# Causal attention and experts on one core: diagonal units dealt among full ones, maxima rows sent before a load, narrow value products paired

**Trace summary.** How to read it: one execution, slowest core, us unless ns; L and a number is a source line. 1 busy time by engine, 2 the same in 40 slices (tenths; PEclk the granted TensorE clock), 3 DMA queues, 4 the chain that set the end, 5 groups by cost and what they waited for, 6 DMA issues and landing times. The chain is left out here.

```text
span 3345.8 us, 61280 instructions
## 1 busy us (share of the span) xinstructions
PE 3040.3 (91%) x19520; PEld 1974.7 (59%) x19520; DVE 2471.4 (74%) x4286; ACT 1498.0 (45%) x1975; POOL 528.4 (16%) x684
## 2 busy tenths in 40 slices
PE   6756998998999989989989999599999999999999
PEld 5643444444444444444444443488888888888888
DVE  6857776777787778677877784577777777777776
ACT  2221565665666566566666667222222322222221
POOL 5650011101110111011101111511121111111110
PEclk9975797888898899688998999799999999999999
DMA  5873011111111121112011201201100011001000
GB/s 181 292 248 95 24 49 49 34 44 51 53 35 45 50 53 36 38 49 60 25 50 48 60 8 42 89 26 32 40 26 27 26 31 29 26 28 42 28 7 13
DMA packets 186190, 183.15 MB, mean 55 GB/s; under 512 B 32176, under 2 KB 131888, under 8 KB 185904
## 3 DMA queue, kind: packets, MB, share of 16 engines
q1 hardware_dynamic: 185904, 179.29, 18.3%
HBM read 109.98 MB, written 69.21 MB: 54 GB/s over the span
## 5 line engine op out<-in xcount | busy, mean ns | idle before, releaser
L840 DVE TENSOR_REDUCE at_part<-at_psm 128x1 f32<-128x512 f32 (+5 forms) x1584 | 1355.6, 887 | 426.2 <-PE at_psm L901 343.3
L773 ACT ACTIVATE at_probs<-at_pss 128x1024 f32<-128x1024 f32 (+3 forms) x1280 | 1081.2, 894 | 653.2 <-PE at_pss L885 648.5
L901 PE MATMUL at_psm<-at_k,at_q 48*128 48x512 f32 (+2 forms) x3584 | 854.3, 394 | 149.2 <-DVE at_part L840 96.0
L901 PEld LDWEIGHTS at_psm<-at_k,at_q 48*128 48x128 f32 x3584 | 487.2, 204 | 781.8 <-DVE at_part L840 578.5
L885 PE MATMUL at_pss<-at_q,at_k 50*128 50x512 f32 (+3 forms) x2560 | 649.8, 433 | 31.7 <-DMA at_q<-m_all 27.0
L970 PE MATMUL at_pso<-at_probs,at_v 128*32 128x512 f32 (+3 forms) x5120 | 672.4, 601 | 0.3 <-POOL at_probs L731 0.2
L1188 ACT ACTIVATE fe_silu<-fe_psg 128x512 f32<-128x512 f32 x256 | 153.0, 598 | 894.9 <-PE fe_psu L1411 894.5
L1411 PE MATMUL fe_psg<-fe_x2s,fe_w_ex 128*128 128x512 f32 x1536 | 405.1, 398 | 20.7 <-DVE fe_h_f L1298 11.1
L1411 PE MATMUL fe_psu<-fe_x2s,fe_w_ex 128*128 128x512 f32 x1536 | 402.3, 396 | 0.0
L885 PEld LDWEIGHTS at_pss<-at_q,at_k 50*128 50x128 f32 x2560 | 341.8, 207 | 94.8 <-ACT at_probs L773 37.0
L1423 PE MATMUL fe_psd<-fe_w_ex,fe_h 128*128 128x256 f32 x3072 | 393.3, 284 | 0.7 <-DVE fe_x L1312 0.7
(11 more groups left out here) (117 smaller groups left out, 1706.0 us busy)
## 6 DMA issues: line engine op xcount, KB each, us to landing
v_all<-pr_v SPq DMA_DIRECT2D x64, 256.0 KB, 4.2
at_q<-q_hi SPq DMA_DIRECT2D x256, 64.0 KB, 2.3
at_k<-k_hi SPq DMA_DIRECT2D x256, 64.0 KB, 2.3
at_v<-v_all SPq DMA_DIRECT2D x64, 256.0 KB, 3.7
pr_x<-in_L_attn_x_dram SPq DMA_DIRECT2D x16, 512.0 KB, 4.4
q_hi<-pr_qk_h SPq DMA_DIRECT2D x16, 512.0 KB, 2.8
q_lo<-pr_qk_l SPq DMA_DIRECT2D x16, 512.0 KB, 3.7
k_hi<-pr_qk_h SPq DMA_DIRECT2D x16, 512.0 KB, 4.6
```

Source lines behind the costliest of these rows:

```text
L773: act.activation(probs[u % RING][:, 2 * half:2 * half + 2, first:], ps_s[half][:, :, first:], ACT.Exp, scale=HD ** -0.5).then_inc(exp_read ...
L840: dve.tensor_reduce(out, values, AX_X, ALU.max).then_inc(reduced, 1)
L901: ins = pe.matmul(ps_m[:, bank, first:first + many * P], q_st[k][stack, h // 2, query:query + P], k_st[k][stack, h // 2, key:key + many * ...
```

**Old kernel.**

- median of 3 runs: 3330.99 us (3316.28 to 3340.51)
- profiled execution: 3347.51 us, its span 3345.8 us
- busy in the span: TensorE / VectorE / ScalarE / GpSimd: 91% / 74% / 45% / 16%
- score products recorded (L885): from 319.0 to 2094.8 us
- value products (L970): 672.4 us busy, 0.3 us idle before them
- maxima reductions (L840): 1355.6 us busy

**Task.**

```python
q = (x @ wq + bq).reshape(B, S, H, hd).transpose(0, 2, 1, 3)
k = (x @ wk + bk).reshape(B, S, H, hd).transpose(0, 2, 1, 3)
v = (x @ wv + bv).reshape(B, S, H, hd).transpose(0, 2, 1, 3)
scores = jnp.einsum('bhqd,bhkd->bhqk', q, k) / jnp.sqrt(jnp.float32(hd))
causal = jnp.tril(jnp.ones((S, S), dtype=bool))
scores = jnp.where(causal[None, None, :, :], scores, neg)
attn = jax.nn.softmax(scores, axis=-1)
out = jnp.einsum('bhqk,bhkd->bhqd', attn, v)
out = out.transpose(0, 2, 1, 3).reshape(B, S, D)
return out @ wo + bo
```

**Change tried.** Before, the units of a query tile go through the key blocks in order, so that the four diagonal units come last. After, each diagonal unit follows a quarter of the tile's full units. The value products of a unit that comes before a narrow unit are held back and issued together with those of the narrow one (if none is already held). SyncE sends the maxima of the next group's first tile before it waits for, and loads, quarter 1. The waits that counted on the old order are counted from the new one.

```diff
-UNITS = [(j, kb, max(0, kb - BLOCKS * j) * P) for j in reversed(range(TILES_B)) for kb in range(BLOCKS * (j + 1))]
+def key_blocks(j):
+
+    order = []
+    for i in range(BLOCKS):
+        order += [*range(i * j, (i + 1) * j), BLOCKS * j + i]
+    return order
+
+
+UNITS = [(j, kb, max(0, kb - BLOCKS * j) * P) for j in reversed(range(TILES_B)) for kb in key_blocks(j)]
+FIRST = {min(u for u, x in enumerate(UNITS) if x[0] == j) for j in range(TILES_B)}
+
+
+def values_order():
+
+    order, held = [], []
+    for u, (j, _, _) in enumerate(UNITS):
+        narrow_next = u + 1 < len(UNITS) and UNITS[u + 1][0] == j and UNITS[u + 1][2] > 0
+        held.append(u)
+        if narrow_next and len(held) == 1:
+            order.append([])
+        else:
+            order.append(held)
+            held = []
+    return order
+
+
+VALUES = values_order()
+
+DIAGONAL = [sum(kb >= BLOCKS * j for j, kb, _ in UNITS[:u + 1]) for u in range(len(UNITS))]
...
                 if not very_first:
                     store_reciprocals(n - 1)
+                if after:
+                    store_maxima(n + 1, 1 - k, 3)
                 if load:
                     next_quarter(n, k, 1)
-                if after:
-                    store_maxima(n + 1, 1 - k, 3)
                 store_output(n, 1)
...
-                if kb == 0 and half == 0:
+                if u in FIRST and half == 0:
...
-                if kb == 0:
+                if u in FIRST:
...
-                    pe.wait_ge(masked, n * (TILES_B * BLOCKS) + (TILES_B - 1 - j) * BLOCKS + kb - BLOCKS * j + 1)
+                    pe.wait_ge(masked, n * DIAGONAL[-1] + DIAGONAL[u])
...
-                                    probs[u % RING][:, h, first:], start=kb == 0, stop=u in LAST)
+                                    probs[u % RING][:, h, first:], start=u in FIRST, stop=u in LAST)
...
-                    times_v(n, k, pair, u)
+                    for v in VALUES[u]:
+                        times_v(n, k, pair, v)
```

**Effect.** Run time went up by 2.5%.

The changed kernel takes 3407.65 us (median of 4 runs, 3385.72 to 3418.53) against 3327.93 us before, a ratio of 1.0246 with a 95% interval of 1.0194 to 1.0299: about 80 us slower, where 93 us less had been forecast. Ratios here leave out executions over 1.5% longer than the fastest of the same kernel, so one can differ from the quotient of two medians.

The account below looks back on a forecast made before the run. The prediction took TensorE to be the limit in attention. It took 27 us of wait and 66 us of clock, 93 us in sum, off 3331 us to forecast 3238 us, with a range of 3180 to 3320 us.

Parts of the forecast that it names:

- the DMA wait at the group border: Attention, border to the next head group: TensorE's first score product waits for row maxima from DRAM, 27.0 us in 11 cases.
- 27 of wait: Group borders in attention: sending the next group's maxima ahead of the quarter load takes about 27 us off the path.
- 66 of clock: Lower TensorE clock after group borders: 8 borders counted, 88 us, less a quarter for VectorE's reductions becoming the limit: 66 us.
- the stop at the end of the program's loop: Every second group border, where the program loops back: expected to keep the clock falling, so 8 of 15 borders counted, 88 us.
- 33.4 us of "issue": Attention: 33.4 us of stops put down to "issue", set beside the 27.0 us of DMA waits at group borders.
- dealing the narrow units and pairing their value products: Attention: said to remove no work, with TensorE hardly idle before those products; counted as nothing.
- The other side that was named: Each of 192 narrow units could cost a new 0.25 us wait, 48 us, clock falling as before; 27 us saved leave 3352 us.

**Why the prediction was wrong.**

The main cause of the measured outcome: the change holds one part that gains 3.3% and two that lose 5.7% together, and the prediction counted nothing for the two. With the maxima rows sent first, and nothing else, the kernel took 0.967 of the time before (3216 us); dealing the diagonal units on top brought it to 0.994; pairing the value products on top of that to 1.025.

- **That the DMA wait at the group border is on the path, and that the lower clock around it costs more than the wait: right, and sized too low.** The forecast for this part was 93 us, 27 of wait and 66 of clock; alone it gained 108 us. Its two terms came out otherwise: the profile of before is 20 us over its median, and against it attention got 127 us shorter, 116 of them busy time (the clock rose from 0.88 to 0.96) and only 11 idle time. The 27 us of wait vanished, but 13 us of it came back as idle time before the maxima products (149.2 to 162.1 us). Nor did every fall come from the wait: in the kernel before, the clock fell for over 8 us at 14 of the 15 borders, at three of them behind stops of about 0.5 us with no wait for the rows.
- **That at every second border the stop at the end of the program's loop would keep the clock falling: right, but priced too high.** With rows first alone all six stops of about 3 us were still there and the clock fell at each, for 58 us in all where it had been low for 123 us at the same six borders; all stretches at the lower clock in attention added up to 117 us against 412. The 33.4 us of "issue" that the prediction put beside the DMA waits were not this stop: they stood before the score products' weight loads, which overlap matmuls. The loop's stops stand before maxima products, 16.6 us in 6 cases.
- **That dealing the narrow units and pairing their value products costs nothing, since they remove no work and TensorE hardly idles before those products: this step failed.** The idle time before the value products (0.3 us) said nothing of what those products were good for. They keep TensorE at work while VectorE empties the banks of the maxima products and ScalarE those of the score products. Held back by one slot in 11 places of a group, they leave TensorE waiting: with dealing and rows first in both, pairing raised its idle time in attention from 118 to 202 us and the waits that a VectorE reduction ends from 96.7 to 170.9 us. These 84 us are more than the 79 us by which the stage grew (1755 to 1835 us), at the same clock of 0.89. With maxima products moved out of the emptied slot the waits for VectorE were 53 us less and those for ScalarE 27 us more (in an execution with a lower clock), and the time stayed where it was. In the old order of units pairs cost mostly through the clock: with rows first in both, attention grew by 239 us, 27 of them idle time and the rest busy time at a clock of 0.83 in place of 0.96.
- **Dealing**, also counted at nothing, costs through the clock: 118 us idle against 131 us with the old order, but a clock of 0.89 against 0.96 and 393 us at the lower level against 117. Attention took 1755 us against 1649 in the profiled executions. Since the program spreads the maxima products by the widths of the units, dealing also moves some of them to other units, and no run parts the two.
- **The other side that was named, a new wait at each of the 192 narrow units (48 us, 3352 us in all)**, was nearest to what came: a new wait there was, with the 176 pairs and not with each narrow unit, and it came to 84 us; but the clock did not fall "as before", it fell in other places: 67 times in attention in place of 32, for 417 us in all, 412 us before. That the two sums agree is chance, since rows first alone brought the sum to 117 us and dealing back to 393.

What the lower of the two levels costs is seen here in pairs of rows: 1.06 and 1.93 us for the same eight value products. The Trainium skill, "TensorE: Matmul & The Clock Gate", section "HAM oscillation — how this bites in real kernels", tells of a kernel that loses its clock at the same DMA wait in every round of its loop. The kernel before agrees with it at 11 of its 15 borders (2.02 us of wait and then half clock at one of them), though these waits, 2.9 us at most, are shorter than the 3 to 5 us of that kernel; the three borders whose clock fell without a wait for the rows are not covered by it.

What stays open: why the dealt order keeps the clock down. That the first tile of a group is to blame was tried and fell: with that tile back in the old order the kernel took 1.003 of the time before. And issuing the held value products after the first third of the next slot, in place of its end, cut the idle time from 202 to 155 us and yet made the kernel slower, 3537 us, at a clock of 0.80; which order of work the clock bears is known here only by trying.

**What to carry to other kernels.**

Where one engine feeds two others through few banks, work that has to wait for neither is what fills its waits: look at what a group of instructions covers, not only at the idle time before it, before you bunch it. A short stop in front of TensorE is worth looking for by its clock afterwards: removing 27 us of waits gained more than 100 us here. Time the parts of a change apart: one of three held all the gain, and it alone is 5.6% faster than the whole (0.9674 / 1.0246).

**What the runs showed of the hardware that was not expected.**

TensorE's clock fell after far smaller stops than the 2 us at the borders. In the changed kernel it fell within a group right behind a stop of 0.72 us, and 62 of its 67 stretches at the lower level are shorter than 8 us. Once low, it can stay low while TensorE has hardly a pause: in the kernel with units dealt and no pairs, one stretch lasted 34 us in which TensorE was idle 3% of the time (here the length, 34.13 us, then TensorE's busy time, 33.23 us, and third from the end the granted clock, 0.50):

```profile
998.25:1032.38 34.13, 33.23 (x147) 15.65 (x148) 17.12 (x21) 13.52 (x15) 1.84 (x5) 0.50 0.20 55
```

And near-equal streams of instructions, with the same 0.42 us stop, ended at the lower level in one kernel and at the full one in another.
